# A mamba and mixture-of-experts block on eight cores: x laid by partition, residual sum in PSUM, front reordered

**Trace summary.** How to read it: one execution, slowest core, us unless ns; L and a number is a source line. 1 busy time by engine, 2 the same in 40 slices (tenths; PEclk the granted TensorE clock), 3 DMA queues, 4 the chain that set the end, 5 groups by cost and what they waited for, 6 DMA issues and landing times.

```text
span 148.7 us, 2881 instructions; the slowest of 8 cores (147.0 to 148.7 us)
## 1 busy us (share of the span) xinstructions
PE 116.5 (78%) x600; PEld 77.3 (52%) x602; DVE 128.2 (86%) x303; ACT 96.3 (65%) x226; POOL 88.8 (60%) x87
## 2 busy tenths in 40 slices
PE   5989999997920084439978688878999999999960
PEld 1333443432400021319977577857468778879950
DVE  4498979899999999999799989897999989487872
ACT  3039488749999967898677996539058773432450
POOL 6308313399999996990999998998723000020043
PEclk9999999998885555555699999999999999999999
DMA  3730007999981699999600015542000000000002
GB/s 78 169 136 0 2 12 129 289 289 297 322 301 41 167 259 291 280 151 185 253 0 4 2 21 46 78 68 77 0 2 4 0 0 0 7 0 0 0 0 71
DMA packets 7259, 14.99 MB, mean 101 GB/s; under 512 B 534, under 2 KB 5270, under 8 KB 6220
## 3 DMA queue, kind: packets, MB, share of 16 engines
q1 hardware_dynamic: 7244, 14.83, 39.3%
HBM read 14.47 MB, written 0.36 MB: 100 GB/s over the span
## 4 chain that ended last, share of the span: by engine, by line
PE 47%; DVE 15%; ACT 15%; issue 13%; POOL 6%; ACTq 1%; POOLq 1%; DVEq 1%
PE HT L1050 7%; DVE hs L1312 6%; PE G L1062 6%; PE HT L879 5%; PE Y L846 5%; PE Y L856 4%; PE G L963 4%; ACT Y L750 3%; PE HT L856 3%; POOL db L598 3%; PE G L879 2%; DVE db L1292 2%; DVE dtu L1257 2%; PE HT L881 1%; PE G L904 1%
## 5 line engine op out<-in xcount | busy, mean ns | idle before, releaser
L564 POOL TENSOR_TENSOR db<-dtu,b_bc 128x1024 f32<-128x1024 f32 x9 | 21.1, 2353 | 2.2 <-DMA b_bc<-b_rows 2.2
L846 PE MATMUL Y<-fw,hc 128*128 128x128 f32 x128 | 20.2, 288 | 1.5 <-POOL hc L578 1.1
L846 PEld LDWEIGHTS Y<-fw,hc 128*128 128x128 f32 x128 | 16.0, 150 | 4.8 <-issue 3.7
L598 POOL TENSOR_TENSOR db<-dtu,b_bc 128x768 f32<-128x768 f32 x9 | 16.6, 1859 | 1.3 <-DVE dtu L1257 1.3
L1050 PE MATMUL HT<-xn1T,w_sb 128*128 128x384 f32 (+1 forms) x64 | 16.5, 383 | 0.3 <-ACT xn1T L773 0.3
L736 ACT ACTIVATE early<-dt,rw 128x128 f32<-128x128 f32 (+1 forms) x40 | 16.0, 466 | 0.0
L1312 DVE TENSOR_TENSOR_SCAN hs<-HT,db 128x770 f32<-128x770 f32 x8 | 14.0, 1751 | 0.3 <-issue 0.3
L802 ACT ACTIVATE hT<-HT 128x384 f32<-128x384 f32 x16 | 7.9, 492 | 9.8 <-PE HT L1050 9.8
L1312 DVE TENSOR_TENSOR_SCAN hs<-early,G 128x770 f32<-128x770 f32 x7 | 12.2, 1750 | 2.2 <-PE G L963 1.7
L1062 PE MATMUL G<-w_sb,hT 128*128 128x128 f32 x96 | 12.8, 278 | 0.0
L503 POOL TENSOR_TENSOR rs_r<-rs_r,neg_half 128x3 f32<-128x3 f32 (+1 forms) x2 | 1.4, 710 | 18.8 <-DVE rs_r L1106 18.8
(11 more groups left out here) (225 smaller groups left out, 293.2 us busy)
## 6 DMA issues: line engine op xcount, KB each, us to landing
b_bc<-b_rows SPq DMA_DIRECT2D x6, 1024.0 KB, 12.3
w_sb<-w SPq DMA_DIRECT2D x2, 1024.0 KB, 19.7
b_bc<-b_rows SPq DMA_DIRECT2D x2, 512.0 KB, 8.2
b_bc<-b_rows SPq DMA_DIRECT2D x3, 256.0 KB, 6.4
trow<-c_rows SPq DMA_DIRECT2D x4, 192.0 KB, 10.2
rw<-rest_w SPq DMA_DIRECT2D x1, 513.5 KB, 6.5
dtu<-c_rows SPq DMA_DIRECT2D x1, 512.0 KB, 11.1
u_own<-c_rows SPq DMA_DIRECT2D x1, 512.0 KB, 16.2
```

What stands on the lines that cost most here:

```text
L564: last = gp.tensor_tensor(halves(big(db, s)), halves(dtu[BEFORE][:, :]), b_bc[:, s * T:(s + 1) * T].unsqueeze(1).to_broadcast([P, H, T]), ...
L598: gp.tensor_tensor(halves(flat_db(n))[:, :, 1:], of_sub(dtu[OWN], j), part(b_bc[:, s * T:(s + 1) * T], j).unsqueeze(1).to_broadcast([P, H, ...
L846: return mm(dst, src, first("ident"), start=start, stop=stop, is_transpose=True)
```

**Starting point.**

| | us |
|---|---|
| median of 3 runs (lowest to highest) | 150.26 (149.97 to 150.3) |
| the profiled execution: its time | 150.54 |
| its span on the slowest core (all cores) | 148.7 (147.0 to 148.7) |
| busy: PE, DVE, ACT, POOL | 116.5, 128.2, 96.3, 88.8 |
| mean granted clock, die 0, die 1 | 0.888, 0.902 |
| groups of POOL in the first loop: L564 x9, L561 x7 | 21.1, 8.9 |

**Task.**

```python
x = L0_attn_x                                    # (4, 1024, 128)
x = x + layernorm(attn(layernorm(x)))
x = x + layernorm(ffn(layernorm(x)))

def attn(x):                                     # selective scan, 256 channels, 16 states
    xn = rms_norm(x) * norm_scale
    u, z = split(xn @ in_proj_w + in_proj_b)
    u = silu(causal_conv4(u) + conv_bias)
    dt = clip(softplus((u @ dt_in_w + dt_in_b) @ dt_out_w + dt_out_b + dt_bias), 0.001, 0.1)
    b, c = tanh(u @ b_proj_w + b_proj_b), tanh(u @ c_proj_w + c_proj_b)
    y = scan(h = exp(dt * a) * h + dt * u * b; y = sum_s c * h) + u * d
    return x + (y * silu(z)) @ out_proj_w + out_proj_b

def ffn(x):                                      # 8 experts of 256, top 2
    w = top2(softmax(x @ Wg)); return sum_e w_e * (relu(x @ W1_e) @ W2_e)
```

**Patch.**

- x is laid out on the host so that every partition has one run of 2 KB. The preceding tokens come in two transfers, of SyncE's queue and ScalarE's, and the statistics of the first two tiles wait for the first alone.
- The bias matmul of the preceding tokens' u goes ahead of its taps' matmuls instead of behind them. The u made by the convolution on VectorE (half 0) is kept in PSUM (u_conv), and is first written from PSUM with a joined bias. Half 1 of the preceding tokens' u is treated before half 0.
- TensorE: b, c and rank of the preceding tokens before the transposition of the own tokens; 11 matmuls of zeros between transpose_x(BEFORE) and project_dt(BEFORE) become 6, in other places; KEEP of the first part 14 to 7.
- ScalarE: onehot behind the two tanh of u, the own tokens' xnT copied behind the two softplus. VectorE: the own tokens' normalization behind silu of the preceding ones. The product x0b goes from VectorE to GpSimd, and its sum with the bias waits for the first dt. The own tokens' second tanh and silu of u go one step later.
- The sum with the residual is written back to PSUM in place of the SBUF tile r, and the statistics and the layernorm read it there.

```diff
-    KEEP = (14, 8)
+    KEEP = (7, 8)
+    U_ORDER = (tuple(range(H))[::-1], tuple(range(H)))
...
-    x_c = [x_before.rearrange("(t p) m -> p t m", p=P), x_own.rearrange("(t p) m -> p t m", p=P)]
+    EARLY_TILES = TT // 2 * P
...
-        u_conv = hc[:, 0:T]
...
+        u_conv = CB[1]
...
-            sp.dma_start(tiles(xt[0][:, :]), x_c[0]).then_inc(x_loaded[0], 16)
+            sp.dma_start(xt[BEFORE][:, 0:EARLY_TILES], x_before[:, 0:EARLY_TILES]).then_inc(x_first, 16)
             sp.wait_ge(row_cleared, 1)
             sp.dma_start(tap_row[0:1, :], tap_line).then_inc(line_loaded, 16)
             sp.dma_start(trow[0:taps + 1, :], tap_rows).then_inc(rows_loaded, 16)
             sp.dma_start(fw[:, :], first_w).then_inc(first_loaded, 16)
-            sp.dma_start(tiles(xt[1][:, :]), x_c[1]).then_inc(x_loaded[1], 16)
+            sp.dma_start(xt[OWN][:, :], x_own).then_inc(x_loaded[OWN], 16)
             sp.dma_start(rw[:, :], rest_w).then_inc(rest_loaded, 16)
...
+            pool.wait_ge(x_centered, 1)
+            pool.wait_ge(rstd_done["x"], 2)
+            for t in range(TT):
+                last = gp.tensor_scalar(tile(x0b, t), tile(xt[OWN], t), rs["x"][OWN][:, t:t + 1], 1.0, ALU.mult, ALU.mult)
+            last.then_inc(x0_ready, 1)
+            pool.wait_ge(x0_ready, 1)
+            pool.wait_ge(out_centered, 1)
+            pool.wait_ge(dt_ready, 1)
+            gp.tensor_tensor(tiles(x0b[:, :]), tiles(x0b[:, :]),
+                             rest("bout").unsqueeze(1).to_broadcast([P, TT, d_model]), ALU.add).then_inc(x0b_ready, 1)
...
-            OWN_PIECES = [(0, lambda: u_half(OWN, 0)), (1, lambda: u_half(OWN, 1)), (4, lambda: projections(OWN)),
+            OWN_PIECES = [(0, lambda: u_half(OWN, 0)), (2, lambda: u_half(OWN, 1)), (4, lambda: projections(OWN)),
...
+            act.dma_start(xt[BEFORE][:, EARLY_TILES:], x_before[:, EARLY_TILES:]).then_inc(x_loaded[BEFORE], 16)
             act.wait_ge(warm_ready, 1)
             ac.activation(no_carry[:, :], zeros[:, 0:H], ACT.Tanh).then_inc(table_loaded, 1)
             act.wait_ge(first_loaded, 16)
+            ac.activation(first("bias_conv", 0, 1), first("bias_u", 0, 1), ACT.Identity, scale=first("tap", HALO, 1),
+                          bias=first("bias_conv", 0, 1)).then_inc(bias_joined, 1)
             ac.activation(wplain[:, :], first("win", 0, P), ACT.Copy, scale=first("nscale")).then_inc(wplain_ready, 1)
             take_xnT(BEFORE)
             act.wait_ge(u_plain_done, 1)
             act.wait_ge(zeroed, 1)
             ac.activation(u_plain[:, 0:T], half(GA, 0), ACT.Identity, bias=first("bias_u", 0, 1)).then_inc(u_plain_taken, 1)
-            act.wait_ge(u_plain_taken, 1)
-            ac.activation(u_conv, u_plain[:, 0:T], ACT.Identity, scale=first("tap", HALO, 1),
+            act.wait_ge(bias_joined, 1)
+            ac.activation(u_conv, half(GA, 0), ACT.Identity, scale=first("tap", HALO, 1),
                           bias=first("bias_conv", 0, 1)).then_inc(tap_done, 1)
 
             act.wait_ge(rest_loaded, 16)
             ac.activation(rest("a_log"), rest("a_log"), ACT.Exp).then_inc(a_exp, 1)
             ac.activation(rest("w_rcb"), rest("w_rcb"), ACT.Copy, scale=0.5).then_inc(w_ready, 1)
+            act.wait_ge(a_exp, 1)
+            ac.activation(rest("a_log"), rest("a_log"), ACT.Copy, scale=-1.0).then_inc(a_ready, 1)
+            for h in U_ORDER[BEFORE]:
+                u_half(BEFORE, h)
             ac.activation(onehot[:, :].rearrange("p (s m) -> p s m", s=states),
                           rest("pick").unsqueeze(2).to_broadcast([P, states, P]), ACT.Copy).then_inc(onehot_ready, 1)
-            act.wait_ge(a_exp, 1)
-            ac.activation(rest("a_log"), rest("a_log"), ACT.Copy, scale=-1.0).then_inc(a_ready, 1)
-            for h in range(H):
-                u_half(BEFORE, h)
-            take_xnT(OWN)
             projections(BEFORE)
             act.wait_ge(bias_ready, 1)
             act.wait_ge(table_loaded, 1)
             ac.activation(table_turn[:, 0:1], zeros[:, 0:1], ACT.Softplus)
             for h in range(H):
                 soft_dt(h)
+            take_xnT(OWN)
             act.wait_ge(b_first, 1)
...
+            def add_bias_u(c, h, **flags):
+                pe.wait_ge(cbias_ready, 1)
+                return mm(half(GU[c], h), cbias[0:taps + 1, h * P:(h + 1) * P],
+                          trow[0:taps + 1, 2 * inner + c * T:2 * inner + (c + 1) * T], **flags)
+
             def project_u(c, h):
 
                 pe.wait_ge(wu_ready, 1)
-                pe.wait_ge(cbias_ready, 1)
                 pe.wait_ge(xnT_taken, c + 1)
                 pe.wait_ge(halo_ready if c else zeroed, 1)
                 for k in range(taps):
 
                     at = k if c else HALO - k
-                    mm(half(GU[c], h), wu[:, k * inner + h * P:k * inner + (h + 1) * P], xnT[c][:, at:at + T],
-                       start=k == 0, stop=False)
-                mm(half(GU[c], h), cbias[0:taps + 1, h * P:(h + 1) * P],
-                   trow[0:taps + 1, 2 * inner + c * T:2 * inner + (c + 1) * T], start=False, stop=True).then_inc(u_done, 1)
+                    last = mm(half(GU[c], h), wu[:, k * inner + h * P:k * inner + (h + 1) * P], xnT[c][:, at:at + T],
+                       start=c == OWN and k == 0, stop=c == BEFORE and k == HALO)
+                if c == OWN:
+                    last = add_bias_u(c, h, start=False, stop=True)
+                last.then_inc(u_done, 1)
...
             transpose_x(BEFORE)
-            keep_clock(2, half(Y, 1))
+            add_bias_u(BEFORE, 1, start=True, stop=False)
             project_u_plain()
             project_u(BEFORE, 1)
             keep_clock(2, half(Y, 1))
+            keep_clock(2, half(Y, 1))
+            project_rcb(BEFORE)
             transpose_x(OWN)
             keep_clock(2, half(Y, 1))
-            project_rcb(BEFORE)
-            keep_clock(5, half(Y, 1))
             project_dt(BEFORE)
             spread_b_first()
...
+            for h in U_ORDER[BEFORE]:
+                silu_u(BEFORE, h)
             normalize_x(OWN)
-            for h in range(H):
-                silu_u(BEFORE, h)
-            dve.wait_ge(rest_loaded, 16)
-            ve.tensor_tensor(rest("bias_dt"), rest("bias_dt"), rest("bias_dt2"), ALU.add).then_inc(bias_ready, 1)
-            dve.wait_ge(bias_ready, 1)
-            ve.tensor_scalar(lo_dt[:, :], rest("bias_dt"), -1.0, ln_lo, ALU.mult, ALU.add)
-            ve.tensor_scalar(hi_dt[:, :], rest("bias_dt"), -1.0, ln_hi, ALU.mult, ALU.add).then_inc(bias_ready, 1)
-            normalize("x", OWN, TT, lambda t: tile(x0b, t), lambda t: tile(xt[OWN], t)).then_inc(x0_ready, 1)
...
+            dve.wait_ge(rest_loaded, 16)
+            ve.tensor_tensor(rest("bias_dt"), rest("bias_dt"), rest("bias_dt2"), ALU.add).then_inc(bias_ready, 1)
             dve.wait_ge(rcb_done, 1)
             ve.tensor_scalar(dtr[0:rank, :], GB[0:rank, :], rest("bias_rcb")[0:rank, :], 1.0, ALU.add,
                              ALU.mult).then_inc(rank_taken, 1)
+            dve.wait_ge(bias_ready, 1)
+            ve.tensor_scalar(lo_dt[:, :], rest("bias_dt"), -1.0, ln_lo, ALU.mult, ALU.add)
+            ve.tensor_scalar(hi_dt[:, :], rest("bias_dt"), -1.0, ln_hi, ALU.mult, ALU.add).then_inc(bias_ready, 1)
             center_out()
...
-                        ve.tensor_tensor(tile(r[j], t), projected(t), tile(part(x0b, j), t), ALU.add).then_inc(r_ready, 1)
+                        ve.tensor_tensor(projected(t), projected(t), tile(part(x0b, j), t), ALU.add).then_inc(r_ready, 1)
                     if t:
                         dve.wait_ge(r_ready, tiles_to(j) + t)
-                        last = ve.bn_stats(st["r"][j][:, 6 * (t - 1):6 * t], tile(r[j], t - 1))
+                        last = ve.bn_stats(st["r"][j][:, 6 * (t - 1):6 * t], projected(t - 1))
...
-                scale_and_add("r", j, xc[j], r[j], part(xt[OWN], j), xc_ready)
+                for t in range(ST[j]):
+                    ve.scalar_tensor_tensor(tile(xc[j], t), projected(t), rs["r"][j][:, t:t + 1], tile(part(xt[OWN], j), t),
+                                            ALU.mult, ALU.add).then_inc(xc_ready, 1)
...
+    def by_token_tile(v):
+
+        return np.ascontiguousarray(v.reshape(TT, P, -1).transpose(1, 0, 2).reshape(P, -1))
...
```

More of the change, by code:

```diff
@@ L60, in mamba_moe @@
 def mamba_moe(nc, x_before, x_own, first_w, tap_line, tap_rows, rest_w, w1, w2, out, taps, states, n_exp, inner, d_ff):
-    d_model = x_own.shape[1]
+    d_model = x_own.shape[1] // TT
     H = inner // P
@@ L219, in mamba_moe @@
         REACH = [[Y[:, 0:T], Y[:, T:2 * T]], [CB[1], CB[0]]]
+        x_first = sem("x_first")
         x_loaded = [sem(f"x_loaded{c}") for c in range(2)]
@@ L239, in mamba_moe @@
             sem(n) for n in ("e_exp", "e_square", "dt_soft", "dt_half", "dt_ready", "later_ready", "dtu_first", "dtu_ready"))
-        shift_ready = sem("shift_ready")
```

(19 more changed lines are left out.)

**Outcome.** Run time went down by 0.68%.

| | before | after |
|---|---|---|
| median, us (runs) | 150.28 (12) | 148.94 (12) |
| ratio after to before, 95% interval | | 0.9932 [0.9915, 0.9948] |
| the profiled execution: time, span | 150.54, 148.7 | 149.64, 148.1 |
| median of the 8 cores' spans | 148.0 | 146.6 |

The kernel became faster by 0.7% (150.28 times 0.0068 is 1.0 us; the two medians are 1.3 us apart), where 2.6 us were forecast.

A forecast was written before the change was run, and what follows sets the result against it. Both touched stretches were taken to lie on the path: GpSimd nearly gapless after b's DMA, TensorE busy from the zeros to the end. 150.26 - 1.5 - 1.1 = 147.7 us, range 146.5 to 149.1.

The forecast's parts named there:

- front: From the start through the first loop: b's earlier DMA and the loop together were to give 1.5 us.
- part before the experts: Layernorm 1.3 us less, seven fewer matmuls of zeros 1.5 us; 1.1 us of this kept.
- Faster, forecast at 0.88: Whole kernel: chance 0.88 that it becomes faster, with 147.7 us predicted.
- From there it is busy to the end: From the end of the zeros before the experts, TensorE has no gaps to the end; 1.1 us kept.
- the loop moves as far as the DMA for b: First loop: GpSimd awaits b's row until 28.72 us, then is nearly without a gap; 1.5 us with b.
- Within the front: Assumed: 0.3 us from x, convolution some 0.3 us earlier with slightly shorter steps, half 1's tanh beside the convolution's end.
- Nothing lost between loop and chain: Between the first loop and the later chain: the sum 150.26 - 1.5 - 1.1 holds no term for a loss.
- The rival, a fall of TensorE's clock in the front or before the experts: Fewer zeros drop TensorE to 1.2 GHz, doubling own projections or the experts' first matmuls: about 152 us; slower 0.07.

The follow-up runs named there:

- the front alone: The changed kernel with the residual sum in SBUF again and 14 matmuls of zeros before the experts: 149.45 us beside 150.43, ratio 0.9941.
- the other part alone: The kernel before with only the residual sum in PSUM and 7 instead of 14 matmuls of zeros: 149.97 us beside 150.43, ratio 0.9962.

**Why the prediction was right in direction and at least twice too large.**

The whole change gave 150.28 to 148.94 us, ratio 0.9932 [0.9915, 0.9948]. The prediction was 150.26 - 1.5 (front) - 1.1 (part before the experts) = 147.7 us. The main cause of the outcome: both terms arrive only in part. The reordered front makes the scans start 1.4 us earlier, and some 0.7 us of it reach the last instruction; alone it shortens the kernel by 0.9 us (149.45 us beside 150.43). The residual sum in PSUM with fewer zeros makes TensorE begin the experts 1.55 us earlier, and 0.65 us of it reach the last instruction; alone it gives 0.6 us (149.97 beside 150.43, an interval that just includes no change). The other 0.9 us come back among the experts, because VectorE is then what TensorE waits for.

- **Faster, forecast at 0.88:** it did become faster, clear of noise. The forecast time gives 2.6 us; measured were 1.0 (by the ratio) to 1.3 (by the medians). The 148.94 us lie inside the range of 146.5 to 149.1, at its upper end.
- **The part before the experts takes 1.3 us off layernorm and 1.5 off the zeros:** right. The three layernorm instructions fell from 2.20 to 0.87 us, and from the zeros to the experts' first matmul it is 4.63 us and not 6.14 (medians of the distances on each core). GpSimd's products go on beside the layernorm as before, but one of its two inputs is in PSUM now. The Trainium skill, "GPSIMD Engine Reference", section 1 (Specifications), has GpSimd contend with VectorE's instructions that have two SBUF inputs. The traces agree: 2.20 us with both inputs in SBUF, 0.87 us with one.
- **"From there it is busy to the end", 1.1 us kept:** the first step that failed. TensorE was busy before because it was the later of two; VectorE's scans and products of the second part were close behind it. VectorE came out of the layernorm 2.33 us earlier, as TensorE did, but GpSimd's products, which had slowed the layernorm, now slowed the next product and scan, to 0.88 and 1.21 us where they had taken 0.39 and 0.68. That left VectorE 1.3 us ahead, and 1.4 at its copy of the first part's logits (114.7 to 113.3 us). TensorE was 2.22 us ahead at its last transposition of VectorE's products before 120 us, and 1.47 at the next, for which it waited 0.6 us. With three zeros more the experts started 0.65 us later, and the second part's logits came no later; with two of VectorE's ranking instructions left out they came 0.5 us earlier. So 0.6 us of the 1.1 were kept.
- **1.5 us from the front, since the loop moves as far as the DMA for b:** the size is near at the first scan (1.39 us), the reason wrong, and so the nearness is luck. The DMA stopped being the wait (GpSimd's second product then waited for VectorE's dt\*u). What sets the loop's end is the own tokens' path, projections on TensorE, then dt between the loop's steps: the own tokens' dt\*u came 0.78 us earlier. Of the other 0.6 us, 0.52 are that product itself, which took 1.75 and not 2.27 us (medians; 1.74 to 2.69 on the cores before), as GpSimd ended the product beside it sooner. When the loop was made to begin a further 1.03 us earlier, by leaving out GpSimd's sum of x0b and bias, the own dt\*u began at the same 35.52 us behind the first softplus.
- **Within the front:** x brought 0.3 us as assumed (first statistics 4.05 to 3.75 us). The convolution started 0.37 us earlier, but its steps in PSUM did not shrink (2.46 and 2.47 us). The tanh of the preceding b came 0.92 us earlier. The own tokens' xnT is now copied behind the two softplus, so that TensorE's projections of them began at 22.46 us and not 22.55: they had almost none of the lead. The own rank still came 0.78 us earlier, as ScalarE was busy with decays when it was due before, and waited 0.54 us for TensorE after.
- **Nothing lost between loop and chain:** the second step that failed, a term put at nothing without a reason. The first part's scans give back 0.55 us, in the change, and 0.78 us with the front alone; with the other part alone they give back nothing (0.1 us the other way). 0.36 us of it are one pause of VectorE ahead of the scan of state 9, with nothing late. With four empty instructions more at VectorE's start it was gone, which points to the place in its program. The rest is TensorE's clock, which this sum had at nothing too. TensorE comes back to 2.4 GHz during the scans. Where that is at most 8.9 us behind the first scan, the scan of state 5 starts 2.27 us behind that of state 4; the later it is, the longer this takes, up to 2.85 us at 10.2 us behind, on the 48 cores of the six traces at the usual clock. In the kernel after it is so on four cores (2.62 to 2.82 us, waiting for TensorE), before on three.
- **The rival, a fall of TensorE's clock in the front or before the experts:** did not come there. But a second fall came in the scans, with the reordered front only, and it costs time. The slowest core of the profile fell from 2.4 to 1.2 GHz between 82 and 92 us (mean granted clock 0.83), after 10 us in which TensorE had been 85% busy at the full clock; from its first scan to its last it took 33.28 us, the other cores 32.2 to 32.8. Its windows:

```profile
core 7: us, PE busy (x) PEld busy (x) DVE busy (x) ACT busy (x) POOL busy (x), PEclk, DMA share, GB/s
72.00:82.00 10.00, 8.45 (x71) 7.67 (x70) 8.94 (x7) 7.92 (x24) 9.04 (x7) 1.00 0.01 2
82.00:92.00 10.00, 8.39 (x59) 8.06 (x59) 8.37 (x7) 7.64 (x24) 8.38 (x6) 0.83 0.17 33
```

The kernel's time is that of its slowest core, and in 9 of its 12 executions that is a core whose low mean clock (at most 0.893) marks this second fall. The slowest core's span has a median of 147.4 us; without those cores it would be 146.95. By this estimate the second fall costs the kernel's time 0.45 us at most, and it is part of why 1.4 us at the end of the median core are 1.0 to 1.3 us of time. What brings it on was not tested.

**What to carry to other kernels.**

An engine without a gap is not proof that it sets the end: look how far behind it the next one is, at the places where they meet, and count a gain only up to that distance; here it was 0.6 us. Where an instruction is slow beside GpSimd, ask which instruction will stand there once it has become short. And take milestones on all cores: a shift of 0.4 us shows in their medians when whole times, with intervals 0.3 to 0.8% wide, can't tell it. Take a distance on each core first and its median then: where the record of one matmul is missing on two cores, as here, the difference of two medians is off by 0.1 us. Last, look at the clock of every core, since the slowest one makes the time.

**What was not expected of the hardware.**

- The same sum on GpSimd took 1.27 us beside a clip on VectorE that took 1.25 (0.43 with GpSimd idle), and 2.24 us beside a scan of 1.23 us, as long as ever, and a dt\*u behind it that took 1.70 (0.67 without the sum). Moving the sum behind the first dt freed 0.8 us of the clip and cost 1.03 us of the product. A clip of the same size that writes to PSUM takes 0.68 us in both kernels.
- A pause of 0.39 us on VectorE, at one instruction, in each kernel that had four instructions fewer ahead of it, with all its inputs done, on every core where no late scan ahead hid it.
- A second fall of TensorE to 1.2 GHz, for 3.4 us, on 11 of 32 cores with the reordered front and on none of 16 without it.
- Three convolution steps of 512 columns cost the same with their sum in PSUM as in SBUF (2.47 and 2.46 us).
